# Attention output rows inside the chunk loop, the running maximum raised first, and four identity transposes per chunk

## The diff under test

The rows of a block of 250 nodes are now finished inside the attention loop, some chunks after its last edge has been merged. The step list of a block runs over thirteen loop iterations: exponential of the maximum on ScalarE, denominator, two half reciprocals and division on VectorE, a turn on TensorE into a spare part of the sums' bank, residual, statistics, square root on ScalarE, and normalisation. SyncE loads the residual and the degrees and stores the result between its edge loads. The old stage stays for inputs that don't fit (a flag `wide`, into which a new test of the chunk bases is folded). In VectorE's list `raise_top` moves ahead of `scale_parts`. TensorE gets `keep_busy` at the head of its list, four transposes of the identity into the bank that `turn_probs` overwrites next. Cut to its core, with outer indentation taken off:

```diff
+PACE = CHUNK * N / E
+LEEWAY = 8
+READY = [min([c for c in range(CH) if (c + 1 - LEEWAY) * PACE - 1 >= (b + 1) * BLK] + [CH - 1]) for b in range(NBLK)]
...
+row_with = {c + 7: b for b, c in enumerate(READY) if c + 7 < CH}
+def row_bank(b):
+    q = READY[b] + 7
+    return bank[4 + q % 2][0:TILE, ROW_COL:ROW_COL + 2 * P].rearrange("p (t d) -> p t d", t=2)
+def nodes_at(b):
+    return slice(b * BLK, (b + 1) * BLK)
+def on(i, steps):
+    for b in range(NBLK):
+        k = i - READY[b] - 5
+        if k in steps:
+            steps[k](b)
+def load_row(sp, b):
+    d = b % 2
+    after(sp, row_added, b - 1)
+    sp.dma_start(row_x[0:TILE, d], node_rows(x1_rows)[:, 2 * b:2 * b + 2, :]).then_inc(row_in[d], 16)
+    sp.dma_start(row_deg[:, d, :], deg_row[:, nodes_at(b)].broadcast_to([P, BLK])).then_inc(row_in[d], 16)
+def store_row(sp, b):
+    d = b % 2
+    sp.wait_ge(row_normed, b + 1)
+    sp.dma_start(node_rows(out)[:, 2 * b:2 * b + 2, :], row_out[0:TILE, d]).then_inc(row_stored[d], 16)
...
                 after(dve, merged, q)
+                if q in row_with:
+                    add_row(row_with[q])
...
+        def lift_row(b):
+            d = b % 2
+            dve.wait_ge(row_exped, b + 1)
+            dve.wait_ge(row_in[d], 32 * (b // 2 + 1))
+            nc.vector.scalar_tensor_tensor(row_exp[:, d, :], row_deg[:, d, :], float(E), row_exp[:, d, :],
+                                           ALU.subtract, ALU.mult).then_inc(row_step[b % 2], 1)
+        def total_row(b):
+            d = b % 2
+            dve.wait_ge(row_step[b % 2], ROW_STEPS * (b // 2) + 1)
+            dve.wait_ge(merged, READY[b] + 1)
+            nc.vector.tensor_tensor(row_exp[:, d, :], acc[:, 1, nodes_at(b)], row_exp[:, d, :],
+                                    ALU.subtract).then_inc(row_step[b % 2], 1)
+        def invert_row(b, half):
+            here = row_exp[:, b % 2, half * TILE:(half + 1) * TILE]
+            dve.wait_ge(row_step[b % 2], ROW_STEPS * (b // 2) + 2 + half)
+            nc.vector.reciprocal(here, here).then_inc(row_step[b % 2], 1)
+        def divide_row(b):
+            d = b % 2
+            dve.wait_ge(row_step[b % 2], ROW_STEPS * (b // 2) + 4)
+            nc.vector.tensor_tensor(acc[:, 0, nodes_at(b)], acc[:, 0, nodes_at(b)], row_exp[:, d, :],
+                                    ALU.mult).then_inc(row_step[b % 2], 1)
+        def add_row(b):
+            d = b % 2
+            dve.wait_ge(row_turned, b + 1)
+            if READY[b] + 7 < CH:
+                dve.wait_ge(summed_up, READY[b] + 7 + (SLOTS + 1))
+            if b >= 2:
+                dve.wait_ge(row_stored[d], 16 * (b // 2))
+            nc.vector.tensor_tensor(row_out[0:TILE, d], row_bank(b), row_x[0:TILE, d], ALU.add
+                                    ).then_inc(row_added, 1)
+        def add_last(b):
+            if READY[b] + 7 >= CH:
+                add_row(b)
+        def stats_row(b):
+            dve.wait_ge(row_added, b + 1)
+            for t in range(2):
+                ins = nc.vector.bn_stats(row_stats[0:TILE, 2 * (b % 2) + t, :], row_out[0:TILE, b % 2, t, :])
+            ins.then_inc(row_step[b % 2], 1)
+        def mean_row(b):
+            dve.wait_ge(row_step[b % 2], ROW_STEPS * (b // 2) + 6)
+            for t in range(2):
+                ins = nc.vector.bn_aggr(row_mean[0:TILE, 2 * (b % 2) + t, :], row_stats[0:TILE, 2 * (b % 2) + t, :])
+            ins.then_inc(row_step[b % 2], 1)
+        def scale_row(b):
+            dve.wait_ge(row_step[b % 2], ROW_STEPS * (b // 2) + 7)
+            both = slice(2 * (b % 2), 2 * (b % 2) + 2)
+            nc.vector.tensor_scalar(row_rstd[0:TILE, both], row_mean[0:TILE, both, 1:2], 1e-5, None, ALU.add
+                                    ).then_inc(row_step[b % 2], 1)
+        def invert_std(b):
+            dve.wait_ge(row_rooted, b + 1)
+            both = slice(2 * (b % 2), 2 * (b % 2) + 2)
+            nc.vector.reciprocal(row_rstd[0:TILE, both], row_rstd[0:TILE, both]).then_inc(row_step[b % 2], 1)
+        def norm_row(b):
+            dve.wait_ge(row_step[b % 2], ROW_STEPS * (b // 2) + 9)
+            for t in range(2):
+                here = row_out[0:TILE, b % 2, t, :]
+                ins = nc.vector.tensor_scalar(here, here, row_mean[0:TILE, 2 * (b % 2) + t, 0:1], row_rstd[0:TILE, 2 * (b % 2) + t, :],
+                                              ALU.subtract, ALU.mult)
+            ins.then_inc(row_normed, 1)
...
                 (lambda c, u, t: compare_tops(c, u, base[c]), 4),
                 (lambda c, u, t: negate(c, u), 3),
+                (lambda c, u, t: raise_top(c, u, base[c]), 4),
                 (lambda c, u, t: scale_parts(c, u, base[c]), 5),
-                (lambda c, u, t: raise_top(c, u, base[c]), 4),
                 (lambda c, u, t: merge(c, base[c]), 5),
                 (lambda c, u, t: own_parts(c, c, u, dst_rel[:, c, :], base[c], landed_at(t), c + 1), 1),
                 (lambda c, u, t: diagonals(c, u), 3),
                 (lambda c, u, t: mask(c, u), 1),
                 (fetch_base, 0),
-                (lambda c, u, t: maximum(c, u), 2)])
+                (lambda c, u, t: maximum(c, u), 2)],
+                lambda i: on(i, {1: lift_row, 2: total_row, 3: lambda b: invert_row(b, 0),
+                                 4: lambda b: invert_row(b, 1), 5: divide_row, 7: add_last,
+                                 8: stats_row, 9: mean_row, 10: scale_row, 11: invert_std, 12: norm_row}))
...
+        def exp_row(b):
+            act.wait_ge(differed, READY[b] + 1)
+            after(act, row_normed, b - 1)
+            nc.scalar.activation(row_exp[:, b % 2, :], mid[:, nodes_at(b)], ACT.Exp, scale=-1.0
+                                 ).then_inc(row_exped, 1)
+        def root_row(b):
+            act.wait_ge(row_step[b % 2], ROW_STEPS * (b // 2) + 8)
+            both = slice(2 * (b % 2), 2 * (b % 2) + 2)
+            nc.scalar.activation(row_rstd[0:TILE, both], row_rstd[0:TILE, both], ACT.Sqrt).then_inc(row_rooted, 1)
...
+                (lambda c, u, t: factors(c, u), 4)],
+                lambda i: on(i, {0: exp_row, 10: root_row}))
...
             pe.wait_ge(differed, q + 1)
+            if not serial and q in row_with:
+                turn_row(row_with[q])
             for j in range(J):
...
+        def turn_row(b):
+            pe.wait_ge(row_step[b % 2], ROW_STEPS * (b // 2) + 5)
+            after(pe, row_added, b)
+            for t in range(2):
+                ins = nc.tensor.transpose(row_bank(b)[:, t, :], acc[:, 0, b * BLK + t * TILE:b * BLK + (t + 1) * TILE],
+                                          ident[:, :])
+            ins.then_inc(row_turned, 1)
+        def turn_last(b):
+            if READY[b] + 7 >= CH:
+                pe.wait_ge(merged, CH)
+                turn_row(b)
+        def keep_busy(q, u):
+            after(pe, saved, q - 1)
+            for j in range(J):
+                nc.tensor.transpose(bank[2 + u % 2][:, j * P:(j + 1) * P], ident[:, :], ident[:, :])
         with pe.If(wide < 1):
             pe.sem_inc(summed_up, SLOTS)
             pe.sem_inc(ea_turned, SLOTS)
-            unrolled([(lambda c, u, t: sum_up(c, u), 4),
+            unrolled([(lambda c, u, t: keep_busy(c, u), 3),
+                        (lambda c, u, t: sum_up(c, u), 4),
                         (lambda c, u, t: turn_probs(c, u), 3),
                         (lambda c, u, t: turn_attr(c, u, t * 16 + 16), 0),
                         (lambda c, u, t: spread_sums(c, u), 3),
                         (lambda c, u, t: turn_scores(c, u), 1),
-                        (lambda c, u, t: score_attr(c, u), 0)])
+                        (lambda c, u, t: score_attr(c, u), 0)],
+                        lambda i: on(i, {6: turn_last}))
...
+        wide = sp.value_load(wide_int[0:1, 0:1], min_val=0, max_val=1)
+        with sp.If(wide > 0):
...
```

More of the change, by code:

```diff
@@ L112, in gnn_program @@
         HOT = (P + 7 * HE) * BATCH // 2
-        work = sb("work", [P, max(5400, 2 * HOT + CHUNK + 3 * P // 2)])
+        work = sb("work", [P, max(6200, 2 * HOT + CHUNK + 3 * P // 2)])
         w0 = sb("w0", [P, LAYERS, P])
@@ L177, in after, with unrolled @@
                 eng.wait_ge(s, n)
-        def unrolled(stages):
-            for i in range(CH + max(lag for _, lag in stages)):
+        def unrolled(stages, also=None):
+            for i in range(CH + (ROW_TAIL if also else max(lag for _, lag in stages))):
                 for f, lag in stages:
@@ L187, in unrolled @@
                         f(c, c % SLOTS, c // SLOTS)
+                if also:
+                    also(i)
         run_buf = cut(0, 2, CHUNK, of=scratch)
@@ L1547, in _ @@
                         with sp.If(wide < 1):
+                            loaded, put = 0, 0
                             for c in range(CH - 1):
                                 u = c % SLOTS
+                                while loaded < NBLK and READY[loaded] < c:
+                                    load_row(sp, loaded)
```

(143 more changed lines are left out.)

88 lines of the change are left out of this document (15 added, 73 removed).

## The program it belongs to

```python
h = (node_features @ W_node.T).reshape(num_nodes, H, HD)
e = (edge_features @ W_edge.T).reshape(num_edges, H, HD)
att = jnp.sum(jnp.concatenate([h[src], h[tgt], e], axis=-1) * a, axis=-1)
att = jnp.where(att > 0, att, 0.2 * att)
m = jnp.maximum(jax.ops.segment_max(att, tgt, num_segments=num_nodes), 0.0)
ex = jnp.exp(att - m[tgt])
denom = jax.ops.segment_sum(ex, tgt) + (num_edges - deg)[:, None] * jnp.exp(-m)
h_prime = jax.ops.segment_sum((ex / denom[tgt])[:, :, None] * h[src], tgt)
out = _layernorm(x + h_prime.reshape(num_nodes, H * HD), axis=-1)
```

## Where the time went without the edit

| what | before |
|---|---|
| median of 3 runs | 4702.7 us (4694.71 to 4721.55) |
| profiled execution, its time | 4665.8 us |
| profiled execution, its span | 4664.1 us |
| TensorE busy | 3896.4 us (84%) |
| VectorE busy | 2836.8 us (61%) |
| ScalarE busy | 1932.7 us (41%) |
| GpSimd busy | 2442.7 us (52%) |
| granted TensorE clock, 3500 to 4000 us | 0.80 |
| granted TensorE clock, 4600 to 4664 us | 0.68 |

### Its profile

The page is one execution under the profiler, slowest core; times in us unless marked ns, Lnnn a source line. Parts: engine busy times, 40 slices in busy tenths (PEclk is TensorE's granted clock), DMA queues, the critical chain, the costliest instruction groups (busy, mean ns, idle before and its releaser), DMA issues. The chain is left out here.

```text
span 4664.1 us, 100126 instructions
## 1 busy us (share of the span) xinstructions
PE 3896.4 (84%) x34767; PEld 3710.3 (80%) x34767; DVE 2836.8 (61%) x10341; ACT 1932.7 (41%) x5208; POOL 2442.7 (52%) x2495
## 2 busy tenths in 40 slices
PE   2999999999699996999946777777778877777776
PEld 2999999999599995999925777777777777777774
DVE  5788888888311113111165777777777777777776
ACT  3444444444200002000034666666665566666663
POOL 3200110110377743777405777777777777777770
PEclk7999999999899998999967888888887788888887
DMA  4333343333677755777513333333333333333322
GB/s 149 143 165 144 158 160 143 162 155 147 212 298 293 290 220 210 291 292 299 199 55 88 80 79 79 80 80 80 79 80 78 78 80 80 78 80 81 81 73 61
DMA packets 231351, 662.45 MB, mean 142 GB/s; under 512 B 73698, under 2 KB 170027, under 8 KB 214856
## 3 DMA queue, kind: packets, MB, share of 16 engines
q1 hardware_dynamic: 146728, 485.67, 27.7%
q0 software_dynamic: 80048, 169.85, 14.3%
q10 hardware_dynamic: 4080, 0.54, 0.1%
HBM read 482.38 MB, written 173.48 MB: 141 GB/s over the span
## 5 line engine op out<-in xcount | busy, mean ns | idle before, releaser
L625 POOL DMA_INDIRECT arena<-att_rows,idx_all x1612 | 1579.1, 980 | 567.6 <-issue 491.0
L683 PE MATMUL bank<-arena 128*128 128x128 f32 (+1 forms) x12250 | 1573.7, 280 | 12.1 <-issue 12.1
L683 PEld LDWEIGHTS bank<-arena 128*128 128x128 f32 x12250 | 1448.2, 193 | 12.6 <-issue 12.6
L625 POOL DMA_INDIRECT work<-h_rows,idx_all x752 | 712.5, 947 | 528.2 <-DMA h_rows<-arena 285.3
L1843 PE MATMUL bank<-work,arena 128*128 128x128 f32 x3224 | 562.2, 328 | 452.6 <-DVE mid L1660 307.5
L1843 PEld LDWEIGHTS bank<-work,arena 128*128 128x128 f32 x3224 | 471.7, 224 | 482.5 <-ACT work L1753 464.8
L1076 ACT COPY arena<-bank 128x392 f32<-128x392 f32 x782 | 381.2, 488 | 608.5 <-PE bank L992 606.5
L992 PE MATMUL bank<-work 128*128 128x100 bf16 x9375 | 530.8, 209 | 66.6 <-DVE work L820 42.3
L992 PEld LDWEIGHTS bank<-work 128*128 128x128 bf16 x9375 | 484.2, 98 | 90.7 <-DVE work L820 55.4
L820 DVE TENSOR_TENSOR work<-work,scratch 128x1600 bf16<-128x1600 bf16 x588 | 546.5, 984 | 0.0
L765 DVE TENSOR_TENSOR scratch<-scratch,bank 128x32 f32 x188 | 35.5, 189 | 755.4 <-PE bank L774 750.8
(11 more groups left out here) (230 smaller groups left out, 5599.3 us busy)
## 6 DMA issues: line engine op xcount, KB each, us to landing
arena<-adjacency SPq DMA_DIRECT2D x76, 3136.0 KB
adjacency<-arena SPq DMA_DIRECT2D x49, 3136.0 KB
scratch<-in_edge_attr SPq DMA_DIRECT2D x402, 128.0 KB
arena<-att_rows,idx_all POOLq DMA_INDIRECT x1612
work<-h_rows,idx_all POOLq DMA_INDIRECT x752
h_rows<-arena SPq DMA_DIRECT2D x24, 256.0 KB
att_rows<-work SPq DMA_DIRECT2D x25, 128.9 KB
work<-in_x SPq DMA_DIRECT2D x25, 125.0 KB
```

The lines of the kernel that those rows point to most:

```text
L625: pool.indirect_dma_start(out=out_rows[:, j, 0:width], out_offset=None, in_=table, in_offset=bass.IndirectOffsetOnAxis(ap=chunk_idx[:, j:j ...
L683: ins = nc.tensor.matmul(agg_bank[b % 2][:, 0:n], h_nodes[:, i, :], source[:, i, 0:n], start=(i == 0), stop=(i == last))
```

## A guess before measuring

The prediction took GpSimd's gathers to bound the attention loop, with the row stage following it; 87 - 14 + 3 - 5 = 71 us off 4702.7 gave about 4632 us, predicted as 4630 us, range 4590 to 4680.

## Measured

The kernel now needs 2.8% less time.

| what | before | after |
|---|---|---|
| median (5 runs each) | 4702.7 us (4682.34 to 4721.55) | 4570.79 us (4566.75 to 4574.24) |
| ratio after to before | | 0.972, interval 0.9688 to 0.9753 |
| profiled execution, its time | 4665.8 us | 4568.94 us |
| its span | 4664.1 us | 4567.2 us |
| VectorE's waits for gathered rows, whole span | 38.6 us, 53 times | 393.1 us, 376 times |

The profiled execution of before was quicker than every timed one (4665.8 us against 4682.34 at the least), so the two traces differ by 96.9 us only.

What follows compares the result with a forecast made beforehand.

Steps and rivals of the forecast that it cites:

- the row stage: Behind the last merge: 87 us follow it, all going except about 14 us for the last of 25 blocks.
- GpSimd sets the pace: In the attention loop: four gathers of 982 ns, each with about 0.30 us of issue, take a chunk's 5.14 us.
- the 3 us: Gain given to raising the maximum first and the identity transposes, in the drain behind the last gather: 3 us.
- Nearly all of the blocks' steps are absorbed; 5 us: In the loop: 24 blocks' VectorE work and table loads fit idle time over a microsecond per chunk; 5 us charged.
- The strongest way to the other side: Loop's own chain is the limit; blocks add about 5 us each, transposes 0.2 us per chunk; near 4760 us; slower: 0.06.

## Looking back

### Why the prediction was too small

The main cause of the 132 us has two halves, of which the forecast had one. Taking the row stage off the end gave 66 us (4636.92 us with the loop's part of the change alone, 4570.79 with all), and freeing the loop's chain gave 60 us (4696.73 us before, 4636.92 with the earlier maximum and the transposes alone). The first half exists only because of the second: with the rows moved into the loop and nothing else, the kernel took 4700.93 us, as long as before.

- **"GpSimd sets the pace, four gathers take 5.14 us, so the earlier maximum and the transposes are worth 3 us": the 3 us are the step that failed.** The two edits were worth 60 us by themselves, which is 57 of the 61 us by which the forecast fell short. That GpSimd set the pace was right for the one traced execution: its gathers follow each other without a break there, and from the last gather to the last merge the changed kernel is 3.5 us shorter, as forecast. What failed is to take that pace as fixed. Between the traces of before and of the two edits alone the loop is 29.1 us shorter, and 28.5 of them are the gathers themselves, 1579.1 us before and 1550.6 after: fewer of them begin beside VectorE's product of 512 columns and run over 1.05 us (204 of 1612 before, 92 with the two edits). And the traced execution was taken for the rule: it took 4665.8 us, and the table ahead of the forecast had the timed runs at 4694.7 to 4721.6. The other 31 us are that difference. No trace shows a timed run of before, so that the chain through TensorE, ScalarE and VectorE held GpSimd up in them is argued: from the kernel with only the rows moved, where GpSimd waited 129.0 us for slots, and from the spread of the times, which with the chain freed stays within 8 us. The warning was in the forecast's own row: VectorE waited for gathered rows in only 53 of 403 chunks, so the chain had hardly any room (401 with the two edits, 376 after the whole change).
- **The row stage, 87 - 14 = 73 us off the path: right.** In the traces the stretch behind the last merge fell from 87.3 to 13.4 us, and in timed runs the move was worth 66 us once the loop had room.
- **"Nearly all of the blocks' steps are absorbed; 5 us": right for the changed kernel, for another reason than the one given.** The mean chunk takes 5.080 us there (2498.6 to 4540.9 us for 402 chunks) and 5.065 us without the rows, so 402 x 0.015 = 6 us. The idle time of VectorE and ScalarE per chunk, on which the forecast leant, was there in the kernel before too, and with the rows alone the chunk still grew from 5.14 to 5.40 us. What the runs suggest is that a step is absorbed where the chain has room against the gathers.
- **The strongest way to the other side, 4760 us: half right.** It named the mechanism that the rows alone showed, blocks pushing a chain that is the limit. But it counted the transposes as 0.2 us of cost in each chunk, and taking them out costs 34 us. Its sum doesn't come out either: 24 blocks of 5 us and 403 chunks of 0.2 us, less the 73 us of the row stage, would be about 4830 us, and not 4760.

What the transposes do shows in TensorE's clock. The four turns of the probabilities take 0.60 us at the upper level and 1.06 at the lower, so the chunks of each level can be counted in a trace; the clock of whole executions is that of every timed run. All three kernels have the rows in the loop and the earlier maximum:

| extra work on TensorE per chunk | time | clock, whole executions | chunks at the upper and the lower level |
|---|---|---|---|
| four transposes of the identity | 4570.8 us | 0.938 to 0.940 | 335 and 61 |
| four products over 8 columns | 4596.7 us | 0.895 to 0.901 | 264 and 138 |
| none | 4604.6 us | 0.870 to 0.891 | 222 and 181 |

From one add on gathered rows to the next, a chunk at the lower level takes 5.81 us without extra work, one at the upper 4.93; with the four narrow products 5.63 and 5.06. So in these three kernels the time goes with the clock, and the chunks at the lower level are the long ones. That the clock alone does it isn't isolated, as the narrow products also take TensorE longer (1.04 us a chunk against 0.63). Raising the maximum late again costs 9 us with the transposes in place (4579.7 us). So each of the two takes most of the chain's excess off, and the transposes more.

What absorbing looks like, on ScalarE in the changed kernel where a block's square root falls (timeline; the two table loads, and the exponentials L1896 of this chunk and the next):

```profile
3506.83 1.28 ACT L1939 ACT_TABLE_LOAD   x1
3508.12 0.20 ACT L1939 ACTIVATE row_rstd<-row_rstd 125x2 f32<-125x2 f32 x1
3508.49 0.17 ACT L1926 COPY scratch<-bank 128x16 f32<-128x16 f32 x1 [0.17 <-PE bank L2028]
3508.56 0.59 ACT L1904 COPY work<-bank 128x512 f32<-128x512 f32 x1
3509.17 1.28 ACT L1896 ACT_TABLE_LOAD   x1
3510.47 0.72 ACT L1896 ACTIVATE work<-work,top 128x512 f32<-128x512 f32 x1
...
3514.23 0.73 ACT L1896 ACTIVATE work<-work,top 128x512 f32<-128x512 f32 x1
```

The next exponential follows 3.76 us later, far less than a chunk's 5.08: the chain catches up, on rows that were gathered meanwhile. From one start of VectorE's maximum to the next, the chunk behind a square root takes 5.98 us on average over 23 blocks and the one after it 4.30, together only 0.1 us over two common ones. With the rows alone the same three chunks around it took 5.95, 6.38 and 4.66 us, 1.6 us over three of before, and other steps cost as well. There the root's loads were the largest part: the trace shows 48 of them in the loop, 61.6 us in all, and with the root replaced by a copy, which leaves one, the rows alone took 4650.8 us, 49 us less by the ratios.

The Trainium skill, "ScalarE: Activation LUTs", section "What ACT_TABLE_LOAD costs", gives about 1283 ns for a load, and the trace agrees (1.28 us). It adds a drain of about 1380 ns at each switch; here the trace shows none, as the instruction after a load starts within 20 ns of its end and the load starts 20 ns behind the copy before it.

It stays open why a gather that begins beside VectorE's product takes longer (in the kernel before 1.16 us on average for the 193 of them, against 0.946 beside an idle VectorE); no run moved the product or the gathers alone.

### What to carry to other kernels

An unbroken row of work on one engine shows who set the pace in the traced execution, but not that the pace is fixed, nor that another limit isn't close behind. Read the spread of that engine's own durations (gathers of 0.945 us, and 204 of 1612 over 1.05), and read its consumer: with room in the chain it waited for gathers in 401 of 403 chunks, and 53 of 403 meant two limits of about equal size. Compare the traced time with the timed ones before building on it (4665.8 us against 4682 and more). Work moved into a loop is free only if the loop's chain is shorter than its pace; here the same move was worth 66 us with room and nothing without, so make the room first. A spread of times (29 us before, 6 us with the chain freed) is a hint that more than one steady engine is at work in the limit.

### What was not expected of the hardware

Products whose result nobody reads made the kernel faster by 34 us, and the granted clock went with it: over whole executions 0.938 to 0.940 with four transposes of the identity per chunk, 0.870 to 0.891 with none. In the kernel before, the four turns of the probabilities took 0.60 us in one chunk and 1.06 in the next, after an idle time of 1.50 us. With four products over 8 columns in place of the transposes TensorE was busy 949 us of a thousand, more than with them (835), and its clock was 0.84 against 0.95.

A gather's length on GpSimd depended on what VectorE was doing when it began: 171 of 193 that began beside a product of 512 columns (L1611 of the kernel before) took over 1.05 us, and none of 478 that began beside an idle VectorE. In the traces of the kernel before, of the two loop edits alone, of the changed kernel and of the one with narrow products, the loop's time differs by what the gathers' does, to within 1 us.
